# Turning two more weight blocks on TensorE instead of by DMA in a graph-attention and expert kernel

## The chip, the cores and the metric

The kernel runs on one core of one Trainium2 chip. A core has TensorE (PE, matrix multiplication into PSUM banks), VectorE (DVE), ScalarE (ACT), GpSimd (POOL) and SyncE (SP), which here only starts transfers. The metric is the device time of one execution in microseconds (us). Three runs of the kernel before gave 507.2, 508.39 and 509.71 us, median 508.39.

## The reference

What is computed, cut to what matters (N = 384 nodes, 1024 features, 16 heads of 64):

```python
x1 = layernorm(x)
q = x1 @ wq.T + bq;   k = x1 @ wk.T + bk;   v = x1 @ wv.T + bv      # the outer products
q2 = q @ wiq.T + biq; k2 = k @ wik.T + bik; v2 = v @ wiv.T + biv    # the inner products, in heads
mask = full((N, N), -inf); mask[src, dst] = softplus(w)[edge_type - 1]   # the later edge wins
attn = softmax(q2 @ k2.T * scale + mask)
x = x + (attn @ v2) @ wo.T + bo
h = layernorm(x); top 2 of the experts for each row
x = x + sum_e weight_e * (silu(h @ w1[e]) * (h @ w3[e])) @ w2[e]
```

Everything is in 32-bit floats outside. The kernel splits each 32-bit operand into a high and a low 16-bit half and sums three of the four products (high by high, high by low, low by high).

## The kernel before

The weights are stored with the output feature along the rows, and TensorE wants the input feature along its partitions, so each block of 128 rows of a weight matrix has to be turned (transposed). A block is 128 x 1024. The outer products take four rounds (`it` = 0 to 3, "first" to "fourth") of six blocks (`k` = 0 to 5: two of wq, two of wk, two of wv); four inner rounds with wiq, wik and wiv follow, then wo, then the experts. "Block (1,4)" below is `it` = 1, `k` = 4, the fifth block of the second round.

A block is loaded into the buffer `raw[k]` by SP, and then turned in one of two ways, which `on_pe` (L321) picks.

- By DMA: ACT scales and rounds the whole block to the high half (L1265, 1024 columns), DVE makes the low half (L1598), and SP starts one transposing transfer of both halves from `xn` into the weight buffer (L458), after waiting for both halves (`w_lo`, L453) and for the product that last used the weight buffer (`mm_done`, L456).
- On TensorE: PE turns the raw 32-bit block in eight 128 x 128 pieces into banks 0 and 1 (`weight_turns`, L794 to L803), ACT writes the high half from each bank into the weight buffer (`w_turned_hi`, L1246, twice 512 columns, L1253), and DVE the low half (`w_turned_lo`, L1580, L1586). SP has then only the next load to start.

Before the change, the outer rounds turn on TensorE: blocks 0, 1, 2, 4 and 5 of the first round, 2 and 5 of the second and the third, and 2, 4 and 5 of the fourth.

PE's stream in an outer round is one `outer_unit` (L830) for each block: `turn_ahead` (L823) turns a later block first (at `k` = 0 block 2, at `k` = 3 block 5, at `k` = 2 block 4 where that one is for TensorE), then the product, 24 matmuls of 384 columns (L772). In the first two rounds, and in two units of the third, four small matmuls follow that spread the edge keys over the partitions (`key_turns`, L784), for the edge mask. Before each product, PE waits for the weights (`w_ready`), and for ACT and DVE to have read the bank that it writes (`y_hi`, `y_ready` of two units earlier). Before `weight_turns`, PE waits for the raw block and until DVE has emptied banks 0 and 1 (`w_lo`, L798).

ACT and DVE run the same order (`w_ahead`, L1273 and L1601): in unit `k` first the halves of a later block (at `k` = 1 those of block 4), then in unit `k`'s own place the result of product `k` (ACT: L1299, L1310; DVE: L1647). DVE has one more task between them where there are edge keys: four comparisons and two small steps (`compare_keys`, L1657 to L1666), after which POOL scatters the edge values to memory (L674). Each engine takes its instructions strictly in the order in which they are written.

`turned` and `nth_on_pe` count how many blocks have gone either way, for the semaphore values.

Of the kernel before, what the change touches and what calls it, by code (L numbers as in the profile page):

```python
# [36 lines left out]
def gnn_moe_kernel(nc, x_d, src_d, dst_d, etype_d, etw_d, wq, bq, wk, bk, wv, bv, wiq, biq,  # L37
# [21 lines left out]
    with ExitStack() as ctx:  # L59
# [3 lines left out]
        def sem(name):  # L63
            return ctx.enter_context(nc.semaphore(name))
# [186 lines left out]
        w_lo = sem("w_lo")  # L251
# [68 lines left out]

        def on_pe(it, k, outer):  # L321

            return outer and (k % 3 == 2 or (it == 0 and k < 2) or (it in (0, 3) and k == 4))

        def nth_on_pe(it, k):
            if it == 0:
                return k if k < 3 else k - 1
            return 3 + 2 * it + k // 3 + (1 if it == 3 and k == 5 else 0)

        def turned(it, k):  # L330
            inner_it = not isinstance(it, int) or it >= 4
            return k // 3 - (0, 2 if inner_it else 1, 7)[k % 3]

        keys_per_unit = [[0, 1, 0, 1, 1, 1], [1, 1, 1, 1, 1, 1], [1, 1, 0, 0, 0, 0]]
        KEY_ROUNDS = len(keys_per_unit)
# [105 lines left out]
        def _(sp):  # L441
# [8 lines left out]
            def turn(it, k):  # L450

                u = 6 * it + k
                sp.wait_ge(w_lo, u + 1)  # L453
                if on_pe(it, k, it < 4):
                    return
                sp.wait_ge(mm_done, u - 2)  # L456
                src = wn[k % 3]
                sp.dma_start_transpose(wbt[k % 3][:].rearrange("p h k c -> p (h k) c"),  # L458
                                       src.rearrange("p h d -> p (h d)")).then_inc(w_landed[k % 3], 16)
# [282 lines left out]
        def _(pe):  # L742
# [19 lines left out]
            def w_ready(it, k, outer=False):  # L762

                if on_pe(it, k, outer):
                    pe.wait_ge(w_lo, 6 * it + (k + 1))
                else:
                    pe.wait_ge(w_landed[k % 3], 32 * it + 16 * turned(it, k))
# [26 lines left out]
            def weight_turns(it, k):  # L794

                pe.wait_ge(raw_in[k], 16 * it + 16)
                if not (isinstance(it, int) and it == 0 and k == 0):
                    pe.wait_ge(w_lo, (0, 1, 2, 0, 3, 5)[k] if it == 0 else 6 * it + (k if it == 3 and k == 5 else k - 1 if k == 4 else k - 2))  # L798
                for half in range(2):
                    for j in range(4):  # L800
                        kk = 4 * half + j
                        mm = pe.transpose(bank[half][:, P * j:P * (j + 1)], raw[k][:, P * kk:P * (kk + 1)], ident[:])  # L802
                    mm.then_inc(w_turned, 1)  # L803

            weight_turns(0, 0)
            layer_norm_turns(0, 1)
            pe.wait_ge(edges_f_ready, 1)
            for j in (2, 3):
                mm = pe.transpose(acc_bank[1][:, 64 * j:64 * j + NB], edges_f[:, j, :], ident[0:NB, 0:NB])
            mm.then_inc(edges_turned, 1)  # L810
            layer_norm_turns(0, 2)
            weight_turns(0, 1)

            w_ready(0, 0, True)
# [8 lines left out]
            def turn_ahead(it, k):  # L823

                if k % 3 == 0:
                    weight_turns(it, k + 2)
                elif on_pe(it, k + 2, True) and k == 2:
                    weight_turns(it, k + 2)
# [132 lines left out]
            def block_ready(b):  # L961

                pe.wait_ge(w_landed[b % 3], 32 * (8 + b // 6) + 16 * turned(8, b % 6))
# [265 lines left out]
        def _(act):  # L1229
# [16 lines left out]
            def w_turned_hi(it, k):  # L1246

                nth = nth_on_pe(it, k)
                if not (isinstance(it, int) and it == 0 and k < 3):
                    act.wait_ge(mm_done, 6 * it + (k - 2))  # L1250
                for half in range(2):
                    act.wait_ge(w_turned, 2 * nth + (half + 1))
                    ins = act.activation(wb[k % 3][0][:, 4 * half:4 * half + 4, :],  # L1253
                                         bank[half][:].rearrange("p (k c) -> p k c", k=4), ACT.Copy, scale=W_SCALE)
                    ins.then_inc(w_half if half == 0 else w_hi, 1)

            def w_part(it, k, outer=False):

                if on_pe(it, k, outer):
                    w_turned_hi(it, k)  # L1260
                    return
                act.wait_ge(raw_in[k], 16 * it + 16)
                if not (isinstance(it, int) and (6 * it + k < 5 or 6 * it + k in (7, 26))):
                    act.wait_ge(w_landed[k % 3], 32 * it + 16 * (turned(it, k) - 1))
                act.activation(wn[k % 3][:, 0, :], raw[k][:], ACT.Copy, scale=W_SCALE).then_inc(w_hi, 1)  # L1265
# [276 lines left out]
        def _(dve):  # L1542
# [37 lines left out]
            def w_turned_lo(it, k):  # L1580

                nth = nth_on_pe(it, k)
                for half in range(2):
                    dve.wait_ge(*((w_half, nth + 1) if half == 0 else (w_hi, 6 * it + (k + 1))))
                    part = slice(4 * half, 4 * half + 4)
                    ins = dve.scalar_tensor_tensor(out=wb[k % 3][1][:, part, :],  # L1586
                                                   in0=bank[half][:].rearrange("p (k c) -> p k c", k=4),
                                                   scalar=W_SCALE, in1=wb[k % 3][0][:, part, :],
                                                   op0=ALU.mult, op1=ALU.subtract)
                ins.then_inc(w_lo, 1)  # L1590
# [557 lines left out]
```

## Time and profile before

| What | Value |
| --- | --- |
| Median of three runs | 508.39 us (507.2 to 509.71) |
| The profiled execution | 508.39 us; span on the core 506.6 us |
| PE busy | 484.0 us, 96% of the span |
| DVE, ACT, POOL busy | 364.5, 274.8, 109.3 us |
| Granted TensorE clock, mean | 0.996 of full speed |
| DMA, main hardware queue | 91.76 MB, 72.8% of the 16 engines' time |

The span begins with the first instruction of the core; 1.8 us of the execution's time lie outside it. The matmuls are pipelined: one of them is shown with a duration that covers more than its share of the engine, so the time that a group of matmuls takes from PE is read from start to start, or from the chain of waits, which gives each piece only the time in which it was the last thing outstanding. The outer rounds lie between about 20 and 119 us of the span, the inner rounds from there to about 262 us.

### The profile page before, as it was taken

To read this page: it belongs to the slowest core of one execution; us is meant where nothing else is said; L and a number is where in the kernel's file an instruction comes from. 1 tells how busy PE (TensorE), PEld (TensorE's weight loads), DVE (VectorE), ACT (ScalarE), POOL (GpSimd) and SP (SyncE) were. 2 spreads that over 40 slices of the span, in tenths; PEclk is the share of its full clock that TensorE was granted. 3 is DMA by queue.
4 is the path that set the end of the run, shared out by engine and by line. 5 is a ranking of instruction groups with operands and counts; after the bars stand their busy time and mean duration, and the time that the engine had idled before them with its cause. 6 is when DMAs were issued, how large, how long until landed. Compare 5 with 4: busy or idle time off the path is not lost.

```text
span 506.6 us, 12147 instructions
## 1 busy us (share of the span) xinstructions
PE 484.0 (96%) x4680; PEld 373.9 (74%) x4680; DVE 364.5 (72%) x813; ACT 274.8 (54%) x484; POOL 109.3 (22%) x142
## 2 busy tenths in 40 slices
PE   7999999999899999999988999979999999999997
PEld 7766666666677777777778999737888787788783
DVE  6599886444666776777778458988766775767787
ACT  3654444445587777777777213343655554655451
POOL 6037877720110010010151000321020000300200
PEclk9999999999999999999999999989999999999999
DMA  8779899989999888778888953297889877997943
GB/s 288 268 214 217 200 196 223 208 249 217 271 245 197 175 180 187 174 176 188 201 213 129 200 133 108 63 277 218 240 235 269 249 217 239 316 286 211 272 147 125
DMA packets 160953, 106.64 MB, mean 211 GB/s; under 512 B 104645, under 2 KB 145893, under 8 KB 160905
## 3 DMA queue, kind: packets, MB, share of 16 engines
q1 hardware_dynamic: 154400, 91.76, 72.8%
q0 software_dynamic: 5024, 10.78, 6.6%
q10 hardware_dynamic: 1480, 3.44, 2.1%
q8 instruction: 32, 0.52, 0.4%
q14 instruction: 17, 0.13, 0.1%
HBM read 74.22 MB, written 7.10 MB: 161 GB/s over the span
## 4 chain that ended last, share of the span: by engine, by line
PE 67%; DVE 16%; issue 8%; ACT 6%; DMA 1%; ACTq 0%; DVEq 0%; POOL 0%; POOLq 0%
PE bank L772 26%; PE bank L1144 13%; PE bank L1158 7%; PE bank L971 6%; DVE xn L1598 2%; PE bank L896 2%; DVE w L1825 2%; PE bank L802 2%; ACT xn L1265 1%; DVE pt L1578 1%; PE bank L791 1%; PE bank L914 1%; PE bank L746 1%; PE bank L1128 1%; ACT y L1352 1%
## 5 line engine op out<-in xcount | busy, mean ns | idle before, releaser
L772 PE MATMUL bank<-xt_hi,w 128*128 128x384 f16 (+1 forms) x416 | 97.0, 314 | 0.0
L1144 PE MATMUL bank<-xn,w 128*128 128x224 f16 x800 | 95.2, 259 | 1.8 <-DVE kt_hi L2065 1.4
L1144 PEld LDWEIGHTS bank<-xn,w 128*128 128x128 f16 x800 | 76.7, 98 | 4.0 <-DVE w L1825 2.2
L1825 DVE SCALAR_TENSOR_TENSOR w<-raw,w 128x1024 f16<-128x1024 f32 x45 | 54.9, 1223 | 17.0 <-ACT w L1409 16.8
L1409 ACT ACTIVATE w<-raw 128x1024 f16<-128x1024 f32 x45 | 47.1, 1053 | 31.4 <-PE bank L1144 29.5
L772 PE MATMUL bank<-xt_lo,w 128*128 128x384 f16 (+1 forms) x208 | 64.1, 314 | 0.0
L1598 DVE SCALAR_TENSOR_TENSOR xn<-raw,xn 128x1024 f16<-128x1024 f32 x44 | 53.8, 1223 | 10.3 <-ACT xn L1265 9.7
L772 PEld LDWEIGHTS bank<-xt_hi,w 128*128 128x128 f16 x416 | 39.7, 98 | 22.7
L674 POOL DMA_INDIRECT edge_mask<-val,place x48 | 51.8, 1078 | 18.4 <-issue 13.4
L1265 ACT ACTIVATE xn<-raw 128x1024 f16<-128x1024 f32 x44 | 46.5, 1056 | 0.3 <-issue 0.3
L1329 ACT ACTIVATE probs<-masked,negmax 128x384 f32<-128x384 f32 x48 | 29.5, 615 | 23.5 <-DVE negmax L1729 22.0
L1144 PE MATMUL bank<-negmask,w 128*128 128x224 f16 x160 | 41.4, 259 | 0.0
L914 PE MATMUL bank<-w,vt_hi 128*128 128x128 f16 x384 | 35.2, 219 | 0.0
L772 PE MATMUL bank<-kt_hi,w 128*128 128x384 f16 x128 | 34.8, 326 | 0.0
L772 PE MATMUL bank<-qt_hi,w 128*128 128x384 f16 x128 | 34.8, 326 | 0.0
L914 PE MATMUL bank<-w,vt_lo 128*128 128x128 f16 x192 | 33.6, 219 | 0.0
L914 PEld LDWEIGHTS bank<-w,vt_hi 128*128 128x128 f16 x384 | 29.7, 98 | 1.1
L1324 ACT ACTIVATE pt<-bank 128x384 f16<-128x384 f32 x48 | 23.2, 482 | 11.7 <-PE bank L746 11.5
L772 PEld LDWEIGHTS bank<-xt_lo,w 128*128 128x128 f16 x208 | 20.4, 98 | 10.9
L1158 PE MATMUL bank<-w,vt_hi 128*128 128x512 f16 (+1 forms) x120 | 27.5, 379 | 0.1
L1578 DVE TENSOR_TENSOR pt<-bank,pt 128x384 f16<-128x384 f32 x48 | 26.5, 551 | 1.7 <-ACT pt L1324 1.6
L1729 DVE CUSTOM_DVE_ANT_0 masked<-bank,negmask 128x384 f32<-128x384 f32 x48 | 26.0, 542 | 1.4 <-PE bank L872 1.4
(269 smaller groups left out, 989.5 us busy)
## 6 DMA issues: line engine op xcount, KB each, us to landing
raw<-in_L_ffn_w SPq DMA_DIRECT2D x62, 512.0 KB, 5.3
raw<-in_L_gnn_wq SPq DMA_DIRECT2D x8, 512.0 KB
raw<-in_L_gnn_wk SPq DMA_DIRECT2D x8, 512.0 KB, 4.6
raw<-in_L_gnn_wv SPq DMA_DIRECT2D x8, 512.0 KB, 4.4
raw<-in_L_gnn_wiq SPq DMA_DIRECT2D x8, 512.0 KB, 4.6
raw<-in_L_gnn_wik SPq DMA_DIRECT2D x8, 512.0 KB, 4.6
raw<-in_L_gnn_wiv SPq DMA_DIRECT2D x8, 512.0 KB, 4.2
raw<-in_L_gnn_wo SPq DMA_DIRECT2D x8, 512.0 KB, 4.5
```

The source lines that it names most:

```text
L674: pool.indirect_dma_start(mask_dram[c], bass.IndirectOffsetOnAxis(ap=place[:, b:b + 1], axis=0), val[:, b:b + 1], None).then_inc(mask_writ ...
L772: mm = pe.matmul(acc, w[wi][:, k, :], act[ai][:, k, :], start=(k == 0 and wi == 0 and ai == 0), stop=(k == KD - 1 and wi == 1))
L914: mm = pe.matmul(acc[:, cols], proj["v"][ai][:, k, cols], wb[2][wi][:, k, :], start=(k == 0 and ai == 0 and wi == 0), stop=(k == KD - 1 an ...
L971: mm = pe.matmul(dst, ot[ai][:, k, P * t:P * (t + 1)], wo_room[b][:, wi, k, :], start=(b % 4 == 0 and k == 0 and ai == 0 and wi == 0), sto ...
L1144: mm = pe.matmul(bank[which][:, 0:CAP], w[wi][:, k, :], xe[ai][:, k, :], start=(k == 0 and wi == 0 and ai == 0), stop=(k == KD - 1 and wi ...
L1158: mm = pe.matmul(out_bank[2 * st + half][0:rows_, :], ht[j % 2][hi_][:, P * st:P * st + rows_], w[wi][:, 512 * half:512 * (half + 1)], sta ...
L1265: act.activation(wn[k % 3][:, 0, :], raw[k][:], ACT.Copy, scale=W_SCALE).then_inc(w_hi, 1)
L1329: act.activation(probs[k % 3][:], masked[k % 2][:], ACT.Exp, scale=-1.0, bias=negmax[:, k:k + 1], accum_out=rowsum[:, k:k + 1]).then_inc(p ...
L1409: act.activation(wb[b][0][:].rearrange("p k c -> p (k c)"), raw[slot][:], ACT.Copy, scale=W_SCALE).then_inc(f_hi, 1)
L1578: dve.tensor_tensor(lo_part, src, hi_part, ALU.subtract).then_inc(t3_split, 1)
L1598: dve.scalar_tensor_tensor(out=wn[k % 3][:, 1, :], in0=raw[k][:], scalar=W_SCALE, in1=wn[k % 3][:, 0, :], op0=ALU.mult, op1=ALU.subtract). ...
L1825: dve.scalar_tensor_tensor(out=wb[b][1][:].rearrange("p k c -> p (k c)"), in0=raw[slot][:], scalar=W_SCALE, in1=wb[b][0][:].rearrange("p k ...
```

## The change

Blocks (1,4) and (2,4) are turned on TensorE, as (0,4) and (3,4) are already. So all four fifth blocks go that way; the counting functions and PE's wait on `w_lo` follow from that.

```diff
         def on_pe(it, k, outer):
-            return outer and (k % 3 == 2 or (it == 0 and k < 2) or (it in (0, 3) and k == 4))
+            return outer and (k % 3 == 2 or (it == 0 and k < 2) or k == 4)
         def nth_on_pe(it, k):
             if it == 0:
                 return k if k < 3 else k - 1
-            return 3 + 2 * it + k // 3 + (1 if it == 3 and k == 5 else 0)
+            return 2 + 3 * it + (2, 4, 5).index(k)
         def turned(it, k):
             inner_it = not isinstance(it, int) or it >= 4
-            return k // 3 - (0, 2 if inner_it else 1, 7)[k % 3]
+            if k == 1 and not inner_it:
+                return -it
+            return k // 3 - (0, 4, 7)[k % 3]
...
-                    pe.wait_ge(w_lo, (0, 1, 2, 0, 3, 5)[k] if it == 0 else 6 * it + (k if it == 3 and k == 5 else k - 1 if k == 4 else k - 2))
+                    pe.wait_ge(w_lo, (0, 1, 2, 0, 3, 5)[k] if it == 0 else 6 * it + (k if k == 5 else k - 1 if k == 4 else k - 2))
```

The change adds two lines, so that line L802 of before is L804 of after, and so on.

How instructions move is shown at the second round; the third changes in the same way. PE before, from the end of product (1,1) (the last L772, then the edge keys' matmuls L784) into product (1,2):

```order
L772 MATMUL bank<-xt_hi,w 128x384
L784 MATMUL bank<-ends,ends_mul 128x128 x4
L772 MATMUL bank<-xt_hi,w 128x384
L772 MATMUL bank<-xt_lo,w 128x384
L772 MATMUL bank<-xt_hi,w 128x384 x2
```

PE after, at the same place:

```order
L774 MATMUL bank<-xt_hi,w 128x384
L786 MATMUL bank<-ends,ends_mul 128x128 x4
L804 MATMUL bank<-ident,raw 128x128 x8
L774 MATMUL bank<-xt_hi,w 128x384
L774 MATMUL bank<-xt_lo,w 128x384
```

Eight turns of the raw block (1,4) stand between the keys' matmuls of unit 1 and the product of unit 2.

ACT before, in units 0 and 1 of the second round (`w` is a weight buffer, `xn` the rounded block for the DMA, `qt_hi` and `y` the two readings of a product):

```order
L1253 ACTIVATE w<-bank 128x512 x2
L1265 ACTIVATE xn<-raw 128x1024
L1299 ACTIVATE qt_hi<-bank,bias 128x384
L1310 ACTIVATE y<-bank,bias 128x384
L1265 ACTIVATE xn<-raw 128x1024
L1299 ACTIVATE qt_hi<-bank,bias 128x384
L1310 ACTIVATE y<-bank,bias 128x384
```

ACT after, at the same place:

```order
L1255 ACTIVATE w<-bank 128x512 x2
L1267 ACTIVATE xn<-raw 128x1024
L1301 ACTIVATE qt_hi<-bank,bias 128x384
L1312 ACTIVATE y<-bank,bias 128x384
L1255 ACTIVATE w<-bank 128x512 x2
L1301 ACTIVATE qt_hi<-bank,bias 128x384
L1312 ACTIVATE y<-bank,bias 128x384
```

The one step from `raw` that stood ahead of the reading of product (1,1) has become two steps from banks 0 and 1, which can't begin before PE has turned the block. DVE changes at the same place in the same way: one L1598 of 1024 columns gives way to two of L1586 (after: L1588) of 512 columns, ahead of the comparisons of unit 1.

SP before, from the transfer of block (1,3) on:

```order
L458 DMA_TRANSPOSE w<-xn 128x16x128
L464 DMA raw<-in_L_gnn_wk 128x1024
L458 DMA_TRANSPOSE w<-xn 128x16x128
L464 DMA raw<-in_L_gnn_wv 128x1024 x2
L458 DMA_TRANSPOSE w<-xn 128x16x128
```

SP after:

```order
L460 DMA_TRANSPOSE w<-xn 128x16x128
L466 DMA raw<-in_L_gnn_wk 128x1024
L466 DMA raw<-in_L_gnn_wv 128x1024 x2
L460 DMA_TRANSPOSE w<-xn 128x16x128
L466 DMA raw<-in_L_gnn_wq 128x1024
```

One transposing transfer is gone from SP's queue here, and one in the third round: of 36 in the program, 34 are left.

## Rows read from the trace of the kernel before

**Rows 1.** The page, busy time of each engine: TensorE.

```profile
PE 484.0 (96%) x4680; PEld 373.9 (74%) x4680; DVE 364.5 (72%) x813; ACT 274.8 (54%) x484; POOL 109.3 (22%) x142
```

**Rows 2.** The page, shares of the chain that ended last.

```profile
PE 67%; DVE 16%; issue 8%; ACT 6%; DMA 1%; ACTq 0%; DVEq 0%; POOL 0%; POOLq 0%
```

**Rows 3.** Busy time by stretch, outer rounds; last: clock, DMA share, GB/s.

```profile
20.00:119.00 99.00, 99.00 (x669) 64.21 (x667) 70.51 (x193) 49.59 (x85) 56.76 (x60) 1.00 0.88 210
```

**Rows 4.** Chain of waits: start us, us on the chain, what.

```profile
43.05 0.88 PE bank L802 x8
...
103.85 0.87 PE bank L802 x8
...
109.50 19.52 PE bank L772 x120
...
131.60 5.61 DMA k<-k
```

**Rows 5.** All turns of weight blocks on TensorE: ns min/median/max, first and last start.

```profile
L802 PE MATMUL bank<-ident,raw x96: 272/273/282, 9.6 to 109.2; 128*128 128x128 f32 x96
```

**Rows 6.** Timeline of PE, first and second round: start us, us.

```profile
24.85 1.04 PE L802 MATMUL bank<-ident,raw 128*128 128x128 f32 x8
...
29.63 1.04 PE L802 MATMUL bank<-ident,raw 128*128 128x128 f32 x8
...
52.02 0.33 PE L772 MATMUL bank<-xt_hi,w 128*128 128x384 f16 x1
...
56.15 1.05 PE L802 MATMUL bank<-ident,raw 128*128 128x128 f32 x8
57.03 0.33 PE L772 MATMUL bank<-xt_hi,w 128*128 128x384 f16 x1
```

**Rows 7.** Timeline of ACT, first and second round.

```profile
25.56 1.08 ACT L1253 ACTIVATE w<-bank 128x512 f16<-128x512 f32 x2 [0.25 <-PE bank L802]
26.53 0.58 ACT L1299 ACTIVATE qt_hi<-bank,bias 128x384 f16<-128x384 f32 x1
26.99 0.59 ACT L1310 ACTIVATE y<-bank,bias 128x384 f32<-128x384 f32 x1
...
52.48 0.57 ACT L1310 ACTIVATE y<-bank,bias 128x384 f32<-128x384 f32 x1
```

**Rows 8.** Timeline of DVE, first and second round.

```profile
26.19 1.29 DVE L1586 SCALAR_TENSOR_TENSOR w<-bank,w 128x512 f16<-128x512 f32 x2
...
50.94 1.22 DVE L1598 SCALAR_TENSOR_TENSOR xn<-raw,xn 128x1024 f16<-128x1024 f32 x1
52.22 0.75 DVE L1657 SCALAR_TENSOR_TENSOR same<-bank,edge,later_than 128x512 f16<-128x512 f32 x1
...
54.42 0.16 DVE L1666 TENSOR_TENSOR place<-kept,spare 128x4 int32<-128x4 f32 x1
...
56.35 0.75 DVE L1657 SCALAR_TENSOR_TENSOR same<-bank,edge,later_than 128x512 f16<-128x512 f32 x1 [1.29 <-PE bank L784]
```

**Rows 9.** Timeline of SP's queue: starting of transfers of blocks (1,4) and (2,4).

```profile
52.18 3.64 SPq L458 DMA_TRANSPOSE w<-xn  x1
55.87 4.88 SPq L464 DMA_DIRECT2D raw<-in_L_gnn_wv  x2
...
78.71 3.64 SPq L458 DMA_TRANSPOSE w<-xn  x1
```

**Rows 10.** POOL's scatters of edge values: the timeline's 21st, then all of them.

```profile
65.42 0.97 POOL L674 DMA_INDIRECT edge_mask<-val,place  x1 [0.30 <-issue]
...
L674 POOL DMA_INDIRECT edge_mask<-val,place x48: 963/970/2024, 36.9 to 102.0; - x48
```

**Rows 11.** PE's first scores, timeline; below, landing of the `k` stack's transfers.

```profile
137.34 0.32 PE L870 MATMUL bank<-k,q 128*128 128x384 f16 x1 [1.40 <-DMA k<-k]
...
DMA to landing us min/median/max: 3.1/3.8/5.6
```

**Rows 12.** Waits of PE's weight loads, whole span: us in total, times, longest.

```profile
PEld bank L772 <- DMA w<-xn: 0.3, 1, 0.3
```

## The prediction

> **What bounds the kernel now.** I read the page first: TensorE is busy for 96% of the span [rows 1] and holds 67% of the chain that ended last [rows 2]. Since matmuls overlap, a busy share proves little, so I went to the stage that the change touches. Over the 99 us of the outer rounds PE has no gap at all, its clock is granted at 1.00 (the 2.4 GHz level), and DVE and ACT are busy for 70.51 and 49.59 us [rows 3]. The chain of waits says the same: it runs on PE alone here, the bursts of weight turns stand in it with 0.87 or 0.88 us each, and so do the products, in one piece of 19.52 us at the end [rows 4]. It leaves PE only at 129.0 us, for ACT and then for a small transfer of the `k` stack. The waits of PE on a turned weight over the whole span come to 0.3 us, once [rows 12], and that one is not in the outer rounds. So PE's own instruction stream sets the time between 20 and 129 us, and the transposing DMAs that feed it set nothing.
>
> **What the change adds on PE.** Two bursts of eight turns of 128 x 128. A single turn is shown with 273 ns [rows 5], but eight of them overlap: from the start of the burst at 56.15 us to the start of the product behind it at 57.03 us is 0.88 us [rows 6], and the chain has 0.88 and 0.87 us for the bursts at 43.05 and 103.85 us [rows 4]. The second of these is block (3,4), the same instructions at the same place in the unit as the two new ones. Two times 0.875 us is 1.75 us, all of it in a stream that has no gap to take it. That is the whole of the main term.
>
> **What it takes away.** Two transposing transfers, for each of which SP's queue shows 3.64 us [rows 9]. Nobody waits for them: product (1,4) came without a gap. I cost their going at nothing. The work that hid them was products (1,2) and (1,3), and with the transfers gone nothing new becomes late; SP even reaches the next loads a little sooner, at about 54.7 us (when the low half is made, below) and not 55.87 us.
>
> One rule speaks for a gain instead. The Trainium skill, "VectorE: DVE Perf Modes", section "The three transpose paths", gives 390 ns for a 16-bit 128 x 128 turn on TensorE and 1309 ns by DMA, and recommends TensorE if PSUM will do as the destination. No run here has that turn by itself; what the rows show is that the DMA's time is off the path. By the rule the change is a gain, by the rows a cost of what PE spends.
>
> **What it moves on ACT and DVE.** ACT now makes the high half of (1,4) from PSUM in two steps and ahead of the reading of product (1,1). The first round has just this pattern with block (0,4), keys included: burst at 24.85 us [rows 6], ACT's two steps from 25.56 us, the readings of the product behind them, the last ending at 26.99 + 0.59 = 27.58 us [rows 7], 2.73 us after the burst began; DVE's low half ends at 26.19 + 1.29 = 27.48 us [rows 8], 2.63 us after it. I put these distances on the new burst, which begins where product (1,2) began, at 52.02 us [rows 6].
>
> - ACT's last reading of product (1,1) ends at 54.75 us, where it ended at 52.48 + 0.57 = 53.05 us [rows 7]. PE wants it before product (1,3), which begins at 57.03 us [rows 6] and with the new burst at 57.91 us. Slack 3.2 us.
> - DVE's low half is ready at 54.65 us. PE wants banks 0 and 1 empty for the turn of block (1,5), which begins at 56.15 us [rows 6], now 57.03 us. Slack 2.4 us.
> - What is queued behind it on DVE: the comparisons of unit 1, which began at 52.22 us [rows 8], now begin at 54.65 us, 2.43 us later, and `place` is written at 56.85 us and not at 54.42 us. POOL wants these places for its sixth group of four scatters, whose first is the 21st, at 65.42 us [rows 10]: slack 8.6 us. PE's key matmuls run two groups ahead of the comparisons and wait for none of them.
> - The lag doesn't pile up. Before the comparisons of unit 2, DVE was idle for 1.29 us [rows 8], and PE's keys for them come 0.88 us later now, at 57.2 us; DVE is through with unit 1 at about 57.4 us. 0.2 us of lag are left, and the third round has keys in two units only.
>
> DVE's own busy time hardly changes (1.29 for 1.22 us) and ACT's neither. The third round is the same picture with fewer keys. So I put these moves at 0 us, with 0 and 2.4 us as ends: the upper end is DVE's delay at the comparisons going onto PE in full, once, in the second round; nothing can come back below zero there, since PE has no gap to give.
>
> **Downstream.** From 129 us on every wait hangs on PE's progress or on what follows it (the scatters end at about 103 us, long before), so the 1.75 us are handed through. The one thing a freer DMA could give back is the transfer of the `k` stack: it takes 5.61 us [rows 4], seven of the kind land in 3.1/3.8/5.6 us, and PE idles 1.40 us for this one [rows 11]. But it is issued 50 us after the later of the two removed transfers, and it competes with loads and transposes of its own stage. I take 0, with -1.8 us (3.8 for 5.6) and -2.5 us (3.1 for 5.6) as ends.
>
> **Sum.** The profiled execution took 508.39 us, of which 506.6 us are span, and it is also the median of the three runs. 508.39 + 1.75 + 0 + 0 = 510.14, so 510.1 us, 0.34% more. A measurement of this kernel tells about 0.5% (2.5 us) from no change, so the likeliest outcome is a real cost that would be called the same time.
>
> **Rivals.**
>
> 1. DVE becomes the bound of the second round. For: in the stretch with keys DVE has only 1.29 us of idle time in a unit [rows 8], and the change holds it for 2.43 us in one. Against: the first round does the same with more DVE work and PE shows no gap, and the slacks above are 2.4 us or more. If it holds, the delay reaches PE once: 508.39 + 1.75 + 2.43 = 512.6 us. It decides when the low half of (1,4) is later than 57.03 us. 8%.
> 2. The new turns don't overlap as the old ones do, or bring down the clock. 8 x 0.273 = 2.18 us for a burst [rows 5], 4.37 us for both, gives 512.8 us. Against it: twelve bursts of this kind are there already (96 turns [rows 5]), those in the outer rounds take 0.88 us, and the clock stands at 1.00 through them [rows 3]. 3%. The Trainium skill, "TensorE: Matmul & The Clock Gate", section "Part 4: PE-mode transpose", has about 275 ns for a turn in a kernel and says that turns don't count as a busy TensorE for the clock gate; by the rule this rival would hold, but the trace agrees only with the 275 ns (273), and shows the clock unmoved.
> 3. Not slower: the DMA time that goes is given back. Its place is the `k` stack's transfer at 131.60 us, its price up to 2.5 us, its point whether loads and transposes still stand in a queue from before at that time. For: a DMA share of 0.88 in the outer rounds [rows 3]. Against: SP waits for DVE and PE before each of its transfers, which leaves no backlog to shorten. With 3.8 us for the transfer 508.39 + 1.75 - 1.8 = 508.3 us, with 3.1 us 507.6 us. 12%. Faster by over 0.5% would need 4.3 us, which no wait on a DMA in the stages behind offers.
> 4. Something that no row shows, such as code or transfers falling otherwise in time, of either sign and over 1 us: 7%.
>
> My forecast has the other 70%.
>
> **Numbers.** The range reaches from 507.9 us (the give-back in good part, or the lower end of the runs' own spread of 2.5 us about the forecast) to 512.3 us, just under rivals 1 and 2. Faster by over 0.5% (under 505.85 us): 0.03. Slower by over 0.5% (above 510.93 us): rivals 1 and 2, and about a tenth of the forecast's own chance by spread, and half of rival 4: 0.20. The same: 0.77.
>
> **What would show it.** The chain of waits has two more pieces of weight turns with 0.88 us each, about 52.2 and 79.6 us, and everything behind the second begins 1.75 us later: the scores' start 137.34 becomes 139.1 us. PE stays without a gap from 20 to about 121 us, with the clock at 1.00. ACT's `y` of product (1,1) ends near 54.8 us and DVE's low half near 54.7 us. Two transposing transfers fewer on SP. Wrong would be: a gap of PE before the turn of block (1,5) or product (1,3) (rival 1), a burst above 1 us (rival 2), or a `k` stack transfer that lands in 4 us or less with the scores' start below 138 us (rival 3).

## The result, and the profile after

The changed kernel took 512.72 us (median of five runs; four lie between 512.36 and 513.32 us, and the fifth, at 523.84 us with a mean clock of 0.987, was disturbed and is left out of the comparison), the kernel before 508.39 us beside it; ratio 1.0083, 95% interval 1.0053 to 1.0114. I had forecast 510.1 us, at most 512.3, and no measurable difference as the likeliest. In three later series the two kernels were timed again, side by side in each: means of 511.20 us (33 runs) and 508.34 us (36 runs), a difference of 2.9 us, 95% interval 2.2 to 3.5. So the change is slower by more than the 1.75 us of my sum, and the first measurement, with 4.3 us, showed more than there is on average.

The page has PE at the same busy time as before ([rows 1]), with 16 matmuls more and a longer span:

```profile
span 510.9 us, 12181 instructions
...
PE 484.7 (95%) x4696; PEld 373.9 (73%) x4696; DVE 364.2 (71%) x815; ACT 275.1 (54%) x486; POOL 106.9 (21%) x142
...
PE 59%; DVE 20%; issue 8%; ACT 7%; DMA 4%; SPq 1%; ACTq 0%; DVEq 0%; POOL 0%
```

The second line answers to [rows 1], the third to [rows 2]: DMA holds 4% of the chain, where it held 1%. The stretch of [rows 3] again, and then five microseconds of the first scores (last three columns: granted clock, DMA share, GB/s):

```profile
20.00:119.00 99.00, 98.50 (x670) 64.51 (x668) 69.89 (x194) 47.99 (x84) 55.09 (x60) 1.00 0.79 197
140.00:145.00 5.00, 4.59 (x18) 2.37 (x19) 1.60 (x5) 2.85 (x7) 0.00 (x0) 0.66 1.11 215
```

PE has a gap of 0.5 us that it didn't have, the DMA share has fallen from 0.88 to 0.79, and the clock, full in the outer rounds, is at 0.66 on average from 140 to 145 us. The chain of waits has the two new bursts, at 52.85 and 80.25 us, beside the old one at 57.86 us; and ahead of them something that isn't the change's (start us, us, what):

```profile
40.65 7.86 DMA w<-xn
48.55 4.07 PE bank L774 x24
52.63 0.23 PE bank L786 x4
52.85 0.88 PE bank L804 x8
53.73 3.90 PE bank L774 x24
57.63 0.23 PE bank L786 x4
57.86 0.88 PE bank L804 x8
...
80.25 0.88 PE bank L804 x8
...
134.02 6.25 DMA k<-k
```

The transposing transfer of block (1,1), started before PE, ACT or DVE reach anything that the change touches, landed after 7.9 us, and product (1,1) waited for it. Further on, PE's timeline (start us, us, engine, line, what; in brackets the idle time before it and who ended it):

```profile
140.41 0.32 PE L872 MATMUL bank<-k,q 128*128 128x384 f16 x1 [2.04 <-DMA k<-k]
...
141.37 0.53 PE L872 MATMUL bank<-k,q 128*128 128x384 f16 x1
141.69 0.53 PE L874 MATMUL bank<-k_lo,q 128*128 128x384 f16 x1
...
158.17 0.33 PE L872 MATMUL bank<-k,q 128*128 128x384 f16 x1 [0.95 <-DMA k<-k]
```

After the wait for the `k` stack ([rows 11]: 1.40 us, here 2.04) the same matmuls follow each other at 0.32 us and not at 0.16: the clock is at its lower level of 1.2 GHz until about 144 us. Then the next stack transfer is late as well. The same two starts in the kernel before were 137.34 and 152.68 us.

So the 4.3 us of this execution add up from the shift of PE's stream at each landmark: 1.75 us bursts and 0.67 us late block (start of the inner value product 128.84 to 131.26 us, +2.42); 0.65 us more for the first stack (+3.07); 2.4 us net for the slower clock and the second stack (+5.49 at 158.17 us). On the way to the first expert product it lost 1.1 us less than the execution before had (from 5.49 to 4.34 at 350.90 us), because that one had its own stretch at the lower clock there, behind 338 us (shown below). Of these terms only the first is surely the change's own; the 0.67 us arise ahead of it, and for the others one profile can't tell.

ACT and DVE did what I had put down (timelines; the 0.67 us of the late block are in their starts):

```profile
53.39 1.09 ACT L1255 ACTIVATE w<-bank 128x512 f16<-128x512 f32 x2 [4.47 <-PE bank L804]
...
54.83 0.59 ACT L1312 ACTIVATE y<-bank,bias 128x384 f32<-128x384 f32 x1
```

```profile
54.02 1.29 DVE L1588 SCALAR_TENSOR_TENSOR w<-bank,w 128x512 f16<-128x512 f32 x2 [2.96 <-ACT w L1255]
55.23 0.74 DVE L1659 SCALAR_TENSOR_TENSOR same<-bank,edge,later_than 128x512 f16<-128x512 f32 x1
```

From the burst's start at 52.69 us the reading of product (1,1) ended 2.73 us later and the low half 2.62 us later (forecast 2.73 and 2.63), and no wait of PE hangs on either.

### The profile page after: what moved, and what is told of

Its sections match the earlier page's. It is cut to its first block, busy times and chain, and to the rows that moved or that the text cites. A ratio compares the mean times of both kernels' runs of the same rounds, so it can differ in the third digit from the quotient of the medians.

```text
span 510.9 us, 12181 instructions
## 1 busy us (share of the span) xinstructions
PE 484.7 (95%) x4696; PEld 373.9 (73%) x4696; DVE 364.2 (71%) x815; ACT 275.1 (54%) x486; POOL 106.9 (21%) x142
## 4 chain that ended last, share of the span: by engine, by line
PE 59%; DVE 20%; issue 8%; ACT 7%; DMA 4%; SPq 1%; ACTq 0%; DVEq 0%; POOL 0%
PE bank L774 22%; PE bank L1146 13%; PE bank L1160 7%; PE bank L973 6%; DVE w L1827 2%; DMA k<-k 2%; DVE xn L1600 2%; PE bank L898 2%; PE bank L804 2%; ACT xn L1267 2%; DMA w<-xn 2%; PE bank L748 1%; DVE pt L1580 1%; PE bank L916 1%; PE bank L1208 1%
## 5 line engine op out<-in xcount | busy, mean ns | idle before, releaser
L1600 DVE SCALAR_TENSOR_TENSOR xn<-raw,xn 128x1024 f16<-128x1024 f32 x42 | 51.3, 1223 | 10.7 <-ACT xn L1267 10.1
L676 POOL DMA_INDIRECT edge_mask<-val,place x48 | 50.1, 1044 | 18.7 <-issue 13.5
L1267 ACT ACTIVATE xn<-raw 128x1024 f16<-128x1024 f32 x42 | 44.4, 1057 | 0.6 <-issue 0.3
```

Source lines behind the costliest of these rows:

```text
L676: pool.indirect_dma_start(mask_dram[c], bass.IndirectOffsetOnAxis(ap=place[:, b:b + 1], axis=0), val[:, b:b + 1], None).then_inc(mask_writ ...
L1600: dve.scalar_tensor_tensor(out=wn[k % 3][:, 1, :], in0=raw[k][:], scalar=W_SCALE, in1=wn[k % 3][:, 0, :], op0=ALU.mult, op1=ALU.subtract). ...
```

## The experiments

Theory 1: the surplus over the bursts belongs to the change (1a: PE's longer stream; 1b: the transfers that are gone, or ACT and DVE; 1c: each added microsecond costs more than itself; 1d: a fixed surplus from a shifted phase). Theory 2: it is chance in the landing of transfers and in the clock. Theory 3: PE's idle time at the first scores lets the clock fall. Theories 4 and 5: the surplus sits in the wait at the first scores, or elsewhere. Differences in us are of means; the run by run spread of one kernel is about 4 us, so that 12 runs give a mean to about 0.4 us (one standard error). "Stretch" below means some 3 us in which PE's granted clock is at its lower level, 0.50 of full speed.

**Both kernels again, unedited.** Three times each.

> The kernel before, unchanged, for a second profile. In the first one the transfers of the k stack kept PE waiting once (1.4 us), the turned block (1,1) was in time, and the clock was full at the first scores. Theory 1 (the surplus of 2.6 us over the two bursts is made in the stage of the first scores, systematically, and belongs to the change): 508.4 us again (ratio 0.995 to 1.005), one wait for the stack of about 1.4 us, full clock at the first scores. Theory 2 (it is chance in the landing of transfers and had little to do with the change): this profile may well show a second wait for the stack or the slower clock level, with a time toward 510 us.

> The changed kernel, unchanged, for a second profile. Theory 1: 512.4 to 513.3 us again, PE waits for the k stack twice (3 us in sum) and the clock falls at the first scores. The gap of 0.5 to 0.7 us before product (1,1), which lies ahead of the first changed instruction, would come back only if it isn't chance. Theory 2: 510 to 511 us in some runs, with one wait for the stack.

> The kernel before, unchanged, for a third profile and as the yardstick for its neighbours. So far its mean over 12 runs was 508.84 us where the same kernel's 63 comparison runs had 507.86 us. If that was chance: ratio 1.000 within 0.002. If a kernel that takes this place is always about 1 us slower than the comparison runs: 1.002 again, and the surplus of the changed kernel shrinks by that.

> The changed kernel for a third profile. The two bursts take 0.88 us each in the trace again. Theory 2 (the surplus is chance events and the clock's level): mean about 1.8 us above the neighbour e10. Theory 1: 3 us or more above it.

> The kernel before, unchanged, beside e13 and e14. 508.0 us in the mean; its profile has a start of 18.3 or 19.9 us and one or two waits for the stack.

> The changed kernel, unchanged, in the same place. Theory 4 and what was measured so far: 3 to 3.5 us above e15 in the mean, of which the trace shows 1.76 us as the two bursts in every execution.

Measured against the kernel before: e0 1.0013 (0.9989 to 1.0037), e10 0.9992 (0.9967 to 1.0018), e15 0.9997 (0.9970 to 1.0024); e1 1.0072 (1.0045 to 1.0099), e11 1.0061 (1.0032 to 1.0089), e16 1.0047 (1.0022 to 1.0073). Means 508.84, 508.00 and 508.20 us; 511.40, 511.60 and 510.69 us. The kernel before in an experiment's place differs from its comparison runs by no more than chance (508.34 us on average against 508.07). The changed kernel's profiles show the bursts with 0.88 us each time, e.g. e16 (chain of waits), in which the outer rounds have no other new piece:

```profile
52.17 0.88 PE bank L804 x8
...
79.57 0.88 PE bank L804 x8
```

The profiled e16 took 510.52 us and e15 508.42: 2.10 us, 1.76 of them bursts. Laid side by side, the stages of all profiles are rigid: from the start of the first outer product to the inner value product 110.53 us plus the added or removed matmuls, or up to 2.5 us more where a turned block came late; 112.1 to 112.2 us from the second score stage (152.68 us in the first profile of the kernel before) to the output product; 160.0 to 160.1 us for the experts' end. What varies from one execution to the next is the start (18.3 to 18.6 or 19.9 to 20.2 us), a late turned block, the wait and the clock at the first scores, and the turn to the expert stage (80.5 to 82.7 us).

The start and the turn are the clock again, as the granted clock read in steps of 2 us shows. One window of each of four profiles, in this order: before, the changed kernel, e1, e15 (third number from the end: the clock):

```profile
340.00:342.00 2.00, 2.00 (x9) 1.27 (x8) 1.74 (x3) 1.09 (x2) 0.00 (x0) 0.50 0.91 284
142.00:144.00 2.00, 2.00 (x8) 0.98 (x7) 0.56 (x2) 1.39 (x6) 0.00 (x0) 0.50 1.05 212
14.00:16.00 2.00, 2.00 (x11) 2.00 (x11) 1.75 (x6) 1.52 (x4) 0.00 (x0) 0.50 1.02 417
266.00:268.00 2.00, 2.00 (x18) 1.67 (x16) 0.75 (x4) 0.05 (x1) 1.42 (x1) 0.50 0.04 8
```

The stretches stand in four places only: between 13 and 18, 141 and 146, 264 and 272, and 338 and 346 us. The three profiles with the late start (e1, e7, e8) have the first, the eight with a turn of 81.6 us or more one of the last two, and the ten others, with 80.5 to 81.0 us, neither. The mean clock that each run lists counts them: the five profiles with 0.999 or 1.000 have none (e0, e4, e6, e9, e12), the twelve with 0.995 to 0.997 one, and e13, with 0.993, two. Sorted by that mean clock, the runs of the kernel before fall into steps, and the changed kernel's lie above them at each step:

| Mean clock | Stretches | Kernel before | Changed kernel |
| --- | --- | --- | --- |
| 0.999 or more | 0 | 506.98 us (75 runs) | 509.65 us (6) |
| 0.995 to 0.997 | 1 | 508.70 us (74) | 511.15 us (23) |
| 0.993 | 2 | 510.52 us (14) | 513.76 us (4) |

(Two more runs of the kernel before, at 0.990, took 513.4 us on average.) A stretch goes with about 1.8 us, and most of the spread of one kernel is their number. At an equal number, a least-squares fit over the 33 and the 36 runs puts the changed kernel 2.6 us above the kernel before (95% interval 2.3 to 3.0); the changed kernel's runs have 0.94 stretches on average and the neighbours' 0.81, which is the other 0.2 of the 2.9 us.

The unedited kernel before has late stacks too. In e10 PE waited for both stacks, which in the first profile it had done once:

```profile
137.96 0.32 PE L870 MATMUL bank<-k,q 128*128 128x384 f16 x1 [1.72 <-DMA k<-k]
...
154.12 0.33 PE L870 MATMUL bank<-k,q 128*128 128x384 f16 x1 [0.66 <-DMA k<-k]
```

**The turns alone, and the transfers gone alone.**

```diff
 # e4: kernel before, in outer_unit
                 turn_ahead(it, k)
+                if it in (1, 2) and k == 2:
+                    pe.wait_ge(w_lo, 6 * it + 3)
+                    for n in range(8):
+                        pe.transpose(bank[n // 4][:, P * (n % 4):P * (n % 4 + 1)], ident[:], ident[:])
 # e5: kernel before, in SP's turn (counts adapted)
-                if on_pe(it, k, it < 4):
+                if on_pe(it, k, it < 4) or (it in (1, 2) and k == 4):
                     return
```

> The kernel before, with eight idle turns (of the identity, into banks 0 and 1) on PE ahead of product (1,2) and of product (2,2); the DMA transposes, ACT and DVE as before. Theory 1a (PE's longer stream alone does it): +4.3 us, 512.7, with the waits and the slower clock of the changed kernel. Theory 1b (the surplus comes from the transfers that are gone or from ACT and DVE): +1.75 us, 510.1, and one wait for the stack.

> The kernel before without the transposing transfers of blocks (1,4) and (2,4): those two products use the weights of the block before, so part of the result is not computed. Theory 1b: slower than before although work is left out, by up to 2.6 us. Theory 1a and my prediction: 508.4 us, no change (ratio 0.995 to 1.005).

e4: 1.0061 (1.0038 to 1.0085), +2.9 us on the mean of all runs of the kernel before. e5: 1.0000 (0.9974 to 1.0026). So the whole effect, surplus included, comes with PE's longer stream, and the transfers that go neither give nor take within e5's interval of 0.26%. Theory 1b is out. In e4's profile the idle turns cost what real ones do:

```profile
52.28 0.88 PE bank L836 x8
...
79.67 0.88 PE bank L836 x8
```

The profiled e5 shows that a late block needs no change in PE's stream at all; its line is of product (1,1), from a transfer that it shares with the kernel before:

```profile
49.61 0.34 PE L774 MATMUL bank<-xt_hi,w 128*128 128x384 f16 x1 [1.46 <-DMA w<-xn]
```

**More turns, one block, and fewer matmuls.** e6 is e4 with `range(24)`; e2 has `it in (0, 1, 3)` in `on_pe`; e7 takes parts out:

```diff
 # e7, in outer_unit, for it in (1, 2) and k == 2
-                product(acc_bank[k % 2][:, 0:N], wb[k % 3], xt, range(KD), True)
+                product(acc_bank[k % 2][:, 0:N], wb[k % 3], xt, (0, 1, 2, 3, 6, 7), True)
```

> The kernel before with 24 idle turns (three bursts' worth) ahead of products (1,2) and (2,2) each; all else as before. Direct cost 48 turns x 0.11 us = 5.3 us. Theory 1c (each microsecond put into PE's stream costs more than itself, about 1.6 us for one, since transfers and waits behind it suffer): +8.5 us. Theory 1d (a fixed surplus of about 1 us from a shifted phase of transfers against PE): +6.3 us. Theory 2 (the surplus is chance and the clock's level): +5.3 us, and about +5.3 us among the runs with a mean clock of 0.999 or more.

> Only block (1,4) goes to TensorE, (2,4) stays with the DMA: half of the change. Direct cost 0.88 us. Theory 2: +0.9 us over e10. Theory 1 (a surplus that comes with any shift, or with the second round's traffic): +2 us or more.

> The kernel before, with products (1,2) and (2,2) over six of their eight parts (twelve matmuls of 384 columns fewer in sum; part of the result isn't computed). Direct gain 12 x 0.1625 us = 1.95 us. Theory 1c: -3 us. Theory 1d: -1 us or anything, as the phase shifts here too. Theory 2: -1.95 us.

e6: 1.0154 (1.0119 to 1.0189), some +7.5 us for 5.3 us of turns; only five runs went into it. e2: 1.0038 (1.0014 to 1.0062), +1.9 us for 0.88. e7: 0.9963 (0.9943 to 0.9983), -2.0 us for -1.95. The added matmuls cost 1 to 2.2 us more than themselves, and the removed ones seem to come back in full. But eight of e7's twelve runs have no stretch at the lower clock, more than the kernel before has. At an equal number of stretches (a fit over all runs, standard error 0.2 us, for e6 0.4) e2 is at +1.9, e4 at +2.7, the changed kernel at +2.5, e6 at +7.6, e7 at -1.4 and e5 at -0.3 us. Beyond what the turns take themselves that is 1.0, 0.9, 0.8 and 2.3 us, and e7 gives back 0.6 us less than it should. Theory 1c, with -3 us for e7, is out, and so is theory 2, by which nothing would be left over; 1d, about 1 us for any shift, fits all but e6. What makes a shift cost is not shown: the profiles of e2 and e4 have no wait that the kernel before can't have too. e6's profile has one more late block: 0.47 us, at 115.36 us.

**Idle turns at the first scores.**

```diff
 # e8: kernel before; e9: changed kernel; in att_step of PE, ahead of the stack wait
+                    if first and k == 0:
+                        for n in range(12):
+                            pe.transpose(bank[0][:, P * (n % 4):P * (n % 4 + 1)], ident[:], ident[:])
```

> The kernel before, with 12 idle turns (1.3 us) on PE ahead of its wait for the stack transfers at the first scores, where it idles anyway. Theory 3 (PE's idle time at the first scores lets the clock fall there in some executions, at about 1.5 us each): fewer runs at a mean clock of 0.997, the mean time down by 0.3 to 0.7 us. Theory 2: 0.

> The changed kernel with the same 12 idle turns ahead of the wait at the first scores. Theory 3: the fall of the clock there goes, and the mean time comes down from 511.4 us by about 1 us, more than in the kernel before, so that the difference of the two filled kernels is 1.8 us. Theories 1c and 1d: the difference to the filled kernel before stays at 2.7 to 3.5 us.

e8: 1.0012 (0.9995 to 1.0028). e9: 1.0053 (1.0029 to 1.0077). Means 508.76 and 510.60 us: the difference of the filled kernels is 1.8 us with a standard error of 0.4, as theory 3 had it. But of the 1.0 us by which it shrank, 0.4 us is the kernel before having become slower (508.34 to 508.76 us), which theory 3 did not have, and 0.6 us the changed one having become faster. A fill of 1.3 us can delay the scores where the stack would have landed early; that this is what happened in e8 is argued, not shown. In e9's profile the stack had landed when the fill was through, the scores followed without a wait, and the clock of the whole execution was 1.000:

```profile
137.71 1.47 PE L868 MATMUL bank<-ident 128*128 128x128 f32 x12
139.07 0.32 PE L875 MATMUL bank<-k,q 128*128 128x384 f16 x1
```

**No wait for the stack at the first scores.**

```diff
 # e13: kernel before; e14: changed kernel
-                        pe.wait_ge(stacked[par], 32 * r + (32 if par == 0 else 0))
+                        if not first:
+                            pe.wait_ge(stacked[par], 32 * r + (32 if par == 0 else 0))
-                    q_stack = q2_hi[par][hh]
+                    q_stack = xt[0][:, 0, :] if first else q2_hi[par][hh]
```

> The kernel before, but the first six score products read the normed input instead of the stacked q and k, and so don't wait for the first stack transfers (these heads' attention isn't computed). All transfers are still issued. Theory 4 (the surplus sits in the wait at the first scores, with the fall of the clock and the second stack's wait that follow): 1.4 to 2.4 us less than the kernel before, 506 us, hardly a run below a mean clock of 0.999 from this place. Theory 5 (it sits elsewhere: start, code, late blocks): the same gain here, but see the next.

> The changed kernel with the same edit. Theory 4: it lies 1.8 us above its neighbour e13, no more: the two bursts alone. Theory 5: 3 us or more above e13, as the changed kernel lies above the kernel before.

e13: 0.9981 (0.9946 to 1.0017), mean 508.32 us: the expected 1.4 to 2.4 us didn't come. e14: 1.0037 (1.0006 to 1.0069), mean 510.70 us, 2.4 us above e13 with a standard error of 0.8: it can't tell 1.8 from 3. (With the clock's stretches counted the difference is 2.4 with 0.3, which speaks against theory 4: most of the surplus is there without the wait.) The profile of e13 shows where the gain went in that execution: the next in line is the turned block (4,4), late as well, and the clock falls; the profile of e14 has no such wait. (The second line is the window in e13, 0.91 the clock.)

```profile
140.03 0.34 PE L772 MATMUL bank<-kt_hi,w 128*128 128x384 f16 x1 [2.31 <-DMA w<-xn]
```

```profile
130.00:150.00 20.00, 17.68 (x176) 12.85 (x174) 11.73 (x21) 13.06 (x24) 2.10 (x4) 0.91 1.12 254
```

**The other direction.** `it in (0,)` in `on_pe`: block (3,4) by DMA.

> The other direction: block (3,4), on TensorE in the kernel before, goes by DMA; of the fifth blocks only (0,4) stays. If PE's stream is all that counts, the burst at 103.7 us goes and the time falls by 0.88 us. If the transfer comes late there, PE waits at product (3,4) for up to what it gains or more: 0 or slower.

1.0051 (1.0020 to 1.0082): slower than the kernel before by 2.3 us in the mean, though PE has a burst less. The profile, of one of the fastest executions (507.52 us), shows product (3,4) waiting, which is 0.6 us more than the burst saved:

```profile
114.02 0.34 PE L777 MATMUL bank<-xt_hi,w 128*128 128x384 f16 x1 [1.47 <-DMA w<-xn]
```

SP had issued that transfer from 103.95 to 109.11 us. The other 1.7 us of the mean are in no profile of this kernel. None of the versions that compute everything beats the kernel before.

## Why the prediction was wrong

- **What bounds the kernel.** Right: PE's stream is what counts in the outer rounds; e5 and e7 confirm it from both sides.
- **The two bursts, 1.75 us.** Right: 0.88 us each in every profile, real and idle turns alike. Rival 2 (turns that don't overlap, a clock that falls with them) is out: the clock stayed at 1.00 through 48 added turns.
- **What it takes away, 0.** Right, within the interval of e5.
- **What it moves on ACT and DVE, 0.** Right, to 0.01 us; rival 1 is out. e4, which leaves ACT and DVE alone, costs the same.
- **Downstream, 0.** This is the step that failed. I wrote that "the 1.75 us are handed through" and took 0 with bounds of -1.8 and -2.5 us: a gain only. The waits for transfers behind (and ahead of) the bursts can also grow. In the profiled execution they and the clock gave +3.7 us up to 158 us, of which 1.1 us came back later. On average, as e4 shows with turns alone, a longer PE stream brings 1.1 us on top of itself. The ends were wrong even as a gain: PE idled only 1.40 us for the stack [rows 11], so no faster transfer could have given back 1.8 or 2.5 us, and this first stack transfer was never near the 3.8 us that I put in (5.2 to 6.3 us on the chain of the first profiles and of e0, e1, e10, e15 and e16). Rival 4, "something that no row shows", is nearest, and it had 7% and no price. The rows were there: a stack transfer that lands in 3.1 to 5.6 us, a PE wait that hangs on it [rows 11], a DMA share of 0.88 [rows 3].
- **The clock.** The prediction asked only whether turns bring it down, and took the mean of 0.996 in the table as a constant. It is one stretch at the lower level, which other executions don't have, or have elsewhere or twice, with 1.8 us each. In the changed kernel's profile it stood at the first scores and cost about 1.5 us.
- **Numbers.** The 2.9 us of the pooled runs would have been inside the range (511.2 us); 512.7 was not, and part of that is bad luck: none of the four runs was without a stretch, where 6 of the later 33 were, and the profiled one had a late block ahead of the change. A single profile was taken as the kernel's behaviour, and its waits as fixed.

What stays open: on average 1.1 us (95% interval 0.5 to 1.7) more than the bursts, of which 0.9 us (0.5 to 1.2) remain at an equal number of stretches, so that the clock is not the main part. That this surplus comes with a longer PE stream is shown (e4). Where it sits is not. The four profiles of each kernel (the first, e1, e11, e16 against the first, e0, e10, e15) have 0.9 us of it: 0.3 in a start at the lower clock (e1), 0.2 in the late block of the first profile, both ahead of the change, and 0.4 in the wait for the first `k` stack, 1.88 us on average against 1.47. That wait is 1.7 to 2.1 us in all seven profiles with added turns and the wait unedited (these four, e2, e4, e6) and 0.9 to 1.8 us in the four of the kernel before and in e7; e5, without added turns, has 1.97 us. Too few, and e14 against e13 speaks against it as the whole. A plausible cause, only argued, is that some transfer is late more often when PE's stream is shifted against it.

## What to carry to other kernels

Where one engine runs without a gap, what is added to its stream costs at least its start-to-start time, and relieving a queue that nobody waits for gives nothing. But a stretch behind it that waits for transfers is no fixed block: give such waits a bound on the slow side too, from the spread of landings in the trace, before calling a cost of 0.3% certain. Taking a wait away can move PE to the next late transfer, as e13's profile shows. And look at where the clock is low before comparing two profiles: a mean of 0.996 here is one stretch of some 3 us, worth as much as the two added bursts, and comparing runs of equal mean clock nearly halves the spread.

## What was not expected of the hardware

- Transposing transfers of one size land very differently: in the changed kernel's first profile with a median of 4.4 and at most 7.5 us from issue, and on the chain one stands with 7.86 us. Blocks came late in the profiles of the changed kernel, e5, e6, e11, e12 and e13, by 0.5 to 2.3 us: (1,1) in the changed kernel's and in e5's, (3,3) in e5's and e6's, (3,4) in e12's, (4,4) in e11's and e13's.
- The length of PE's wait at the first scores does not tell whether the clock falls behind it. It fell after 2.04 us (the changed kernel) and after 1.97 us (e5), and stayed full after 2.14 us (e2), 1.92 us (e11) and 1.82 us (e0). The lines of e5 and e2:

```profile
140.54 0.32 PE L872 MATMUL bank<-k,q 128*128 128x384 f16 x1 [1.97 <-DMA k<-k]
139.06 0.32 PE L875 MATMUL bank<-k,q 128*128 128x384 f16 x1 [2.14 <-DMA k<-k]
```

- Executions of one kernel, unedited, differ in whether and where the clock falls: in the kernel before behind 338 us (the first profile, e10), behind 264 us (e15) or not at all (e0).
